# The filters' setup merged into the prologue's block, and the taps' small products in turns over TensorE's four row quarters

## The chip, the cores and the metric

The kernel runs on all 8 cores of one Trainium2 chip. Each core works on 2 of the 16 images and has the same program; no core talks to another. The metric is the device time of the slowest core in microseconds, the median over runs.

## What is computed

Four layers in a chain, each added to its input after a group norm (groups of 3 channels): x is [16, 96, 32, 32].

```python
x = x + L0(gn(x))   # a likelihood: four small per-channel matrices with tanh between them, at x-0.5 and x+0.5
x = x + L1(gn(x))   # a long convolution: a 55x55 kernel made by a small network, applied by FFT
x = x + L2(gn(x))   # a selective scan (state space) over 1024 pixels
x = x + L3(gn(x))   # an involution with 5x5 taps
```

What the change touches is made from parameters alone, ahead of the images' work:

```python
m = softplus(mats[i])                      # L0: weights of the four matrices
logits = einsum('coi,cin->con', m, logits) + biases[i]
logits = logits + tanh(factors[i]) * tanh(logits)
...
h = sin(f1 * (W1 @ z + b1))                # L1: z is [32, 55*55], W1 [32, 32]
h = sin(f2 * (W2 @ h + b2))
k = W3 @ h                                 # [96, 55*55]: the taps
k = k * (exp(-distance_map * abs(deltas)) + shift)
```

## The kernel before, in words

`program` (L2193) runs three blocks, each a set of five instruction streams (VectorE, ScalarE, TensorE, GpSimd, SyncE) with a barrier of all engines between blocks: `setup` (L221), `stage_a` (L378: L0 and the front of L1) and `stage_c` (the rest). Every engine's order is the order of the code; semaphores hold the streams together. `Chain.link` issues an instruction that counts up a semaphore and waits for it.

`setup` loads the filters' parameters (`pm`, `pf`, `pb`, `mask`), makes softplus on VectorE and ScalarE (Exp, Ln), and writes block-diagonal weights (`w2u`, `w3`, `w4`, and in `w2` the rows for the linear part). TensorE passes the offsets through the matrices in three groups of three small products (L318, L322, L326), each followed by an addition on VectorE that gives `c2`, `c3`, `c4`. SP issues the loads of the filters, of image 0 and of the L1 network (`MLP_LOADS`) here.

`stage_a` has turns -1, 0, 1, 2 (`turns`, L530). Turn 0 and turn 1 work on image 0 and 1 in 12 units each (`UNITS`): a tanh on ScalarE (`first`, L808), a product (`second` on TensorE, L902), tanh and a fused addition (L816, L589), and a third product (L909). Turn -1 is the prologue:

- VectorE: `signs` (L550 to L552), the statistics of image 0 (L360 to L363), the spread of the group means (L633 to L635), `angles(0)` with six operations for each of the two column parts (L561 to L568: a reduction of the angle modulo 2 pi), the guard (L641), the normalisation of image 0 (L646), `angles(1)`, and `taps` (L578), eight products of a PSUM bank with `decay`.
- ScalarE, `network`: Identity with scale and bias (L847), Sin (L851), and between the two layers the exponential of the decay (L855, 128x2640).
- GpSimd: distance times |delta| (L774, 128x2640), the inverse root for the norm (L769), the decay's shift (L780, 128x2640), then the preparation of L2's weights (L784 to L788).
- TensorE: layer 0's products (L955, 32x32 weights, one product in each quarter of rows and columns), the group sums (L922), layer 1's products (L955), the taps (L972). A tap product has 32 rows of one quarter `q`, 64 columns of one half `g`, and 48 columns of `w3t`; one bank takes 7 kernel rows of 2 products. The banks are filled one after the other, `n = 4 * i + q`, and each bank counts up `s_mlp_pe`.
- SP: the spectrum's matrices, image 1, `PREPARED_LOADS`, `REST_LOADS`, then, when image 0 is normalised, 15 copies that spread it over partitions (L747, L749).

Turn 0's first product waits for the mark `taps7` (L578's last). All in turn 0 and behind it follows from there.

## Time and profile before

| | us |
|---|---|
| median of 3 runs (lowest, highest) | 494.32 (494.06, 495.14) |
| the profiled execution | 495.07 |
| span of its slowest core, 6 | 493.3 |
| span of its quickest core, 4 | 489.6 |
| TensorE, VectorE busy in the span | 370.8, 378.6 |
| ScalarE, GpSimd busy in the span | 214.6, 204.7 |

An engine's busy time excludes waits for semaphores. PEclk is the TensorE clock granted by the chip, 1.00 for 2.4 GHz and 0.50 for 1.2 GHz. A timeline's line merges neighbouring instructions of one kind: the number behind x says how many. TensorE's records come two for each product of these 32-bit operands, so "x22" is 11 products. In brackets stands how long the engine was idle before, and what released it. The profile covers one execution; its slowest core is shown unless another is named.

### The profile page before, as it was taken

Reading aid. Unit: us, or ns where it says so; the run is one execution under the profiler, and the core shown is the slowest. Engines: PE = TensorE matmul, PEld = TensorE weight load, DVE = VectorE, ACT = ScalarE, POOL = GpSimd, SP = SyncE. Lnnn points to the kernel's source line nnn. Section 1 sums busy time; section 2 is a strip of 40 time slices with the busy share of each in tenths; the row PEclk is TensorE's granted clock in tenths of the full one; section 3 lists DMA queues with packets and bytes.
Section 4 is the critical chain, followed back from the end, with each engine's and each line's share of the span. In section 5 each row is a group of like instructions: output and inputs, shape, how many; then the busy total and the mean of one; then the engine's idle time right before and its main releaser. Section 6 shows DMA issues by size and latency. Waiting matters only on the chain.

```text
span 493.3 us, 4431 instructions; the slowest of 8 cores (489.6 to 493.3 us)
## 1 busy us (share of the span) xinstructions
PE 370.8 (75%) x1354; PEld 160.9 (33%) x1354; DVE 378.6 (77%) x460; ACT 214.6 (44%) x281; POOL 204.7 (42%) x320
## 2 busy tenths in 40 slices
PE   1417999978795987686498853779547998688886
PEld 1107543223231522232133211223124553235543
DVE  3766677778887403959997989879998999844994
ACT  3253688956510526247925883265932222011000
POOL 0461000100100000069589897184766999990000
PEclk9855799979978598595879976557767799799999
DMA  3770051400000001796279582592585962000600
GB/s 84 159 166 6 0 123 38 116 2 0 0 0 0 3 0 27 169 225 155 65 180 237 143 191 53 124 252 73 123 209 141 244 156 52 1 0 23 200 0 32
DMA packets 17344, 46.53 MB, mean 94 GB/s; under 512 B 5115, under 2 KB 6841, under 8 KB 17197
## 3 DMA queue, kind: packets, MB, share of 16 engines
q1 hardware_dynamic: 17321, 46.26, 39.1%
q8 instruction: 11, 0.18, 0.2%
q14 instruction: 12, 0.10, 0.1%
HBM read 30.45 MB, written 2.62 MB: 67 GB/s over the span
## 4 chain that ended last, share of the span: by engine, by line
PE 27%; DVE 24%; issue 6%; ACT 4%; DMA 2%; POOL 2%; SPq 1%; DVEq 0%; ACTq 0%; POOLq 0%
DVE delta_rows L2024 9%; PE spare L1677 6%; PE ysum L1581 4%; PE spare L1531 3%; PE spare L1592 3%; DVE late L1304 3%; PE ysum L1677 3%; DVE late L1368 3%; PE delta_rows L1696 2%; DMA late<-du_scratch 2%; DVE late L2024 1%; ACT delta_rows L1840 1%; DVE early L2049 1%; PE delta_rows L153 1%; DVE early L2055 1%
## 5 line engine op out<-in xcount | busy, mean ns | idle before, releaser
L1346 POOL TENSOR_TENSOR late<-late,early 128x256 f32<-128x256 f32 x192 | 124.5, 682 | 67.5 <-DMA late<-du_scratch 67.5
L1840 ACT ACTIVATE delta_rows<-delta_rows,w_nega 128x1024 f32<-128x1024 f32 x48 | 52.2, 1087 | 111.3 <-PE delta_rows L1696 111.2
L2024 DVE TENSOR_TENSOR_SCAN delta_rows<-delta_rows,late 128x1024 f32<-128x1024 f32 x38 | 86.9, 2288 | 15.5 <-ACT delta_rows L1840 9.3
L1696 PE MATMUL delta_rows<-dstk,w_sel 96*128 96x512 f32 x96 | 45.7, 562 | 40.7 <-DVE late L1368 31.7
L1368 DVE TENSOR_TENSOR late<-delta_rows,early 128x1024 f32<-128x1024 f32 x38 | 46.5, 1224 | 1.2
L1696 PEld LDWEIGHTS delta_rows<-dstk,w_sel 96*128 96x128 f32 x96 | 18.6, 229 | 74.7 <-DVE late L1368 41.1
L1368 POOL TENSOR_TENSOR late<-late,early 128x256 f32<-128x256 f32 x40 | 31.6, 820 | 26.8 <-DVE late L2024 26.8
L1581 PE MATMUL ysum<-late,w_ysel 128*32 128x512 f32 x192 | 42.6, 799 | 0.0
L1677 PE MATMUL spare<-late,w_eye 128*128 128x384 f32 x100 | 37.1, 517 | 4.5 <-POOL late L1304 4.3
L1304 DVE TENSOR_TENSOR late<-late 128x768 f32<-128x768 f32 x35 | 33.2, 990 | 0.0
L769 POOL TENSOR_TENSOR late<-late 96x1 f32<-96x1 f32 x4 | 2.2, 554 | 74.4 <-DVE late L641 74.4
L1304 POOL TENSOR_TENSOR late<-late 128x192 f32<-128x192 f32 x60 | 29.3, 519 | 3.9 <-DVE late L2129 3.9
L589 DVE SCALAR_TENSOR_TENSOR early<-early,late,h 96x512 f32<-96x512 f32 x24 | 17.7, 738 | 16.3 <-ACT early L816 16.2
L902 PE MATMUL h<-early,late 128*96 128x512 f32 x48 | 28.8, 685 | 0.6 <-DVE late L578 0.6
L1677 PE MATMUL ysum<-late,w_eye 128*128 128x384 f32 x76 | 26.0, 493 | 4.0 <-DVE late L2082 4.0
L909 PE MATMUL h<-early,late 96*96 96x512 f32 x48 | 26.7, 638 | 2.6 <-DVE early L589 2.6
L1677 PEld LDWEIGHTS spare<-late,w_eye 128*128 128x128 f32 x100 | 19.7, 201 | 18.0 <-POOL late L1304 5.2
L816 ACT ACTIVATE early<-h,late 96x512 f32<-96x512 f32 x24 | 16.3, 678 | 15.5 <-PE h L902 15.3
L2024 DVE TENSOR_TENSOR_SCAN late<-delta_rows,late 128x1024 f32<-128x1024 f32 x10 | 22.8, 2277 | 0.0
L597 DVE SCALAR_TENSOR_TENSOR late<-t,late,h 96x512 f32<-96x512 f32 x24 | 17.7, 739 | 2.6 <-ACT t L823 2.4
L514 POOL TENSOR_TENSOR late<-late 96x512 f32<-96x512 f32 x2 | 2.5, 1272 | 40.6 <-ACT late L837 40.6
L823 ACT ACTIVATE t<-h,late 96x512 f32<-96x512 f32 x24 | 16.3, 678 | 6.9 <-PE h L909 6.6
(266 smaller groups left out, 637.6 us busy)
## 6 DMA issues: line engine op xcount, KB each, us to landing
late<-du_scratch SPq DMA_DIRECT2D x48, 512.0 KB, 8.7
dstk<-early SPq DMA_DIRECT2D x16, 192.0 KB, 3.9
early<-late SPq DMA_DIRECT2D x21, 128.0 KB, 2.3
late<-late SPq DMA_DIRECT2D x4, 567.0 KB
early<-bc_scratch SPq DMA_DIRECT2D x4, 512.0 KB, 6.7
late<-late SPq DMA_DIRECT2D x4, 504.0 KB, 5.1
du_scratch<-early SPq DMA_DIRECT2D x4, 384.0 KB, 3.4
late<-late SPq DMA_DIRECT2D x2, 697.5 KB, 7.0
```

What stands on the lines that cost most here:

```text
L589: nc.vector.scalar_tensor_tensor(out=u2[k % 2][:], in0=t2[k % 2][:], scalar=env["tanh_f"][:, 3 + s:4 + s], in1=h2[k % 2][0:C], op0=ALU.mul ...
L597: nc.vector.scalar_tensor_tensor(out=u3[k % 6][:], in0=t3[k % 2][:], scalar=env["tanh_f"][:, 6 + s:7 + s], in1=h3[k % 2][:], op0=ALU.mult, ...
L902: nc.tensor.matmul(h2[k % 2][0:C], env["w2"][:, s, :], tin[par][side][:, s, half(h)], start=True, stop=True).then_inc(s_h2.sem, 1)
L909: nc.tensor.matmul(h3[k % 2][:], env["w3"][:, s, :], u2[k % 2][:], start=True, stop=True).then_inc(s_h3.sem, 1)
L1304: last = engine.tensor_tensor(tapped[(d * TAPS + n) % NP][:].rearrange("p (s h g) -> p s h g", s=SB, h=HEADS)[:, s:s + rows], xs[:, dj, di ...
L1346: last = engine.tensor_tensor(tile(b, q)[:, part], tile(b, q)[:, part], bst[par][:, part], ALU.mult)
L1368: last = engine.tensor_tensor(tile(img, q)[:, part], state(img, q)[:, part], cst[par][:, part], ALU.mult)
L1581: mm = nc.tensor.matmul(py[p, half(h)], env["ysel"][:, g % 4, :], tile(b, 3 * r + i)[:, half(h)], start=False, stop=(g % 4 == 3))
L1677: mm = nc.tensor.matmul(inv_sum(d, k), env["eye128"][:], tapped[(d * TAPS + n) % NP][:, k * SB * C // 2:(k + 1) * SB * C // 2], start=Fals ...
L1696: mm = nc.tensor.matmul(pd[q % 2][:, half(h)], sel, dstk[j][:, half(h)], start=True, stop=True)
L1840: nc.scalar.activation(pd[q % 2][:], pd[q % 2][:], ACT.Exp, scale=env["nega"][:, c * NG + g:c * NG + g + 1]).then_inc(s_da.sem, 1)
L2024: nc.vector.tensor_tensor_scan(state(img, q)[:], pd[q % 2][:], tile(img, q)[:], 0.0, ALU.mult, ALU.add).then_inc(s_h.sem, 1)
```

## The change

`setup` is removed as a block, and what it did is put into turn -1 of `stage_a`. The loads of the network go to ScalarE's own queue, in two groups, with semaphores of their own; `MORE_LOADS` and the filters' go to SP; image 1, `PREPARED_LOADS` and most of `REST_LOADS` are issued by SP in turn 0, behind the 15 copies of image 0. VectorE's turn -1 is written out in a new order. The two GpSimd products over the decay are cut into 8 parts each. ScalarE does the decay's exponential ahead of the first Sin. The tap products run over the four quarters in turn, kernel row by kernel row; VectorE waits for all four banks of a half. TensorE and ScalarE wait for the mark `filters`, which is behind the taps and the second layer's weights (`second_weights`), before turn 0.

```diff
-MLP_LOADS = ("gavg", "z4", "w1t", "w2t", "w3t", "sir", "dsh", "dist")
-PREPARED_LOADS = ("alog", "cw", "win", "sel_f", "perd")
+DECAY_LOADS = ("dsh", "dist")
+MLP_LOADS = ("z4", "w1t", "sir", "alog")
+MORE_LOADS = ("gavg", "w2t", "w3t")
+PREPARED_LOADS = ("cw", "win", "sel_f", "perd")
...
+FIRST_REST = ("fxj", "fxi", "finv", "fout", "eye128")
+REST_LOADS = FIRST_REST + ("inside", "ysel", "biasc", "wz", "wbc", "dd", "wout", "filt")
...
-def setup(nc, env, I):
...
+DECAY_PARTS = 8
...
+        offsets = [logit_all[1][0:C, 400 + 8 * i:406 + 8 * i] for i in range(3)]
...
                 def taps():
 
-                    v.wait_ge(s_decay, 2)
+                    v.wait_ge(s_decay, 2 * DECAY_PARTS)
                     for n in range(8):
                         us = tap_rows(n)
-                        v.wait_ge(s_mlp_pe, 5 + n)
+                        v.wait_ge(s_mlp_pe, 8 if n < 4 else 12)
...
+                if b < 0:
+                    decay_rates()
+                    absolute()
+                    v.wait_ge(x_in[f], 16)
+                    gn_statistics(nc, fc, g0, x[f], st0)
+                    softplus()
+                    group_spread(fc, g0, f, st0)
+                    phases()
+                    filter_blocks()
+                    guard(g0, f, st0)
+                    linear_blocks()
+                    normalise(g0, f, xg[:], x[f][:], st0).then_inc(g0["normed"].sem, 1)
+                    angles(0, 0)
+                    offset(0)
+                    angles(0, 1)
+                    offset(1)
+                    angles(1, 0)
+                    offset(2)
+                    angles(1, 1)
+                    taps()
+                    second_weights()
...
@@ gpsimd
-                    p.wait_ge(s_mlp_dve, marks["sir"])
-                    dist = mlp["dist"].unsqueeze(1).broadcast_to([128, CH, KK])
-                    nc.gpsimd.tensor_tensor(decay[:], dist, mlp["nabs"].unsqueeze(2).broadcast_to([128, CH, KK]), ALU.mult).then_inc(s_decay, 1)
+                    p.wait_ge(s_mlp_dve, marks["nabs"])
+                    for c in decay_parts():
+                        dist = mlp["dist"].unsqueeze(1).broadcast_to([128, CH // DECAY_PARTS, KK])
+                        nc.gpsimd.tensor_tensor(decay[:, c], dist, mlp["nabs"][:, c].unsqueeze(2).broadcast_to([128, CH // DECAY_PARTS, KK]), ALU.mult).then_inc(s_decay, 1)
...
@@ scalar, network
+                    for name in DECAY_LOADS:
+                        a.dma_start(mlp[name], I[name]).then_inc(decay_loaded, 16)
+                    for name in MLP_LOADS:
+                        a.dma_start(mlp[name], I[name]).then_inc(mlp_loaded, 16)
+                    filters()
+                    angles(0)
+                    a.wait_ge(s_decay, DECAY_PARTS)
+                    nc.scalar.activation(decay[:], decay[:], ACT.Exp).then_inc(s_exp, 1)
+                    a.wait_ge(mlp_loaded, 16 * len(MLP_LOADS))
+                    nc.scalar.activation(mlp["alog"], mlp["alog"], ACT.Exp).then_inc(s_exp, 1)
+                    sines(0)
+                    angles(1)
+                    sines(1)
+                    a.wait_ge(filter_loaded, 16 * 4)
+                    nc.scalar.activation(tf[:], pf[:], ACT.Tanh).then_inc(s_filter_act, 1)
+                    a.wait_ge(s_mlp_dve, marks["filters"])
...
@@ tensor
                     if layer == 0:
-                        t.wait_ge(env["mlp_loaded"], 16 * len(MLP_LOADS))
+                        t.wait_ge(mlp_loaded, 16 * len(MLP_LOADS))
+                        t.wait_ge(more_loaded, 16 * len(MORE_LOADS))
...
-                        for q in range(4):
-                            n = 4 * i + q
-                            if n == 7:
-
-                                t.wait_ge(s_mlp_dve, marks["taps0"])
-                            us = tap_rows(n)
-                            for r, u in enumerate(range(us.start, us.stop)):
-                                at_u = (u % QROWS) * KK
-                                for g in range(2):
...
+                        if i == 0:
+                            t.wait_ge(s_mlp_dve, marks["offset2"])
+                        else:
+
+                            t.wait_ge(s_mlp_dve, marks["taps0"])
+                        for r in range(TAPS_AT_ONCE):
+                            for q in range(4):
+                                n = 4 * i + q
+                                us = tap_rows(n)
+                                if us.start + r < us.stop:
+                                    at_u = ((us.start + r) % QROWS) * KK
+                                    for g in range(2):
...
                 if b < 0:
                     layer_product(0)
+                    group_sums(g0, 0, st0, "rows", 0, 12, "mean")
+                    group_sums(g0, 0, st0, "spread", 1, 16, "var")
+                    offset(0)
+                    layer_product(1)
+                    taps_product()
+
+                    t.wait_ge(s_mlp_dve, marks["filters"])
```

VectorE's stream between the first layer's angles and the second's, before (L561 to L568 are the angles, L641 the guard, L646 image 0's normalisation):

```order
L568 TENSOR_SCALAR early<-early 128x384
L641 TENSOR_SCALAR late<-spectrum_bank 96x1
L646 TENSOR_SCALAR late<-x_0,late 96x1024
L561 TENSOR_SCALAR early<-early 128x400
L562 TENSOR_SCALAR early<-early 128x400
L567 SCALAR_TENSOR_TENSOR early<-early 128x400 x3
```

The changed kernel around the normalisation (L624), with the guard (L619), the linear rows (L513 to L490), the first angles (L542 to L549) and an offset (L530):

```order
L619 TENSOR_SCALAR late<-spectrum_bank 96x1
L513 TENSOR_TENSOR early<-early 32x3x3 x3
L516 TENSOR_TENSOR early<-early 32x9
L517 TENSOR_TENSOR early<-early 32x9
L490 TENSOR_TENSOR late<-late,early 32x288
L624 TENSOR_SCALAR late<-x_0,late 96x1024
L542 TENSOR_SCALAR early<-early 128x400
L543 TENSOR_SCALAR early<-early 128x400
L548 SCALAR_TENSOR_TENSOR early<-early 128x400 x3
L549 TENSOR_SCALAR early<-early 128x400
L530 TENSOR_TENSOR late<-logits,late 96x6
```

The normalisation stood behind the first layer's two sets of angles and stands ahead of them now, and the offsets' additions, which were in `setup`, stand between the sets.

TensorE's tap products before, to the first unit (L902):

```order
L972 MATMUL h_1<-early 64x48 x14
L972 MATMUL logits<-early 64x48 x28
L972 MATMUL spectrum_bank<-early 64x48 x14
L972 MATMUL h_0<-early 64x48 x14
L972 MATMUL h_1<-early 64x48 x14
L972 MATMUL h_0<-early 64x48 x14
L972 MATMUL h_1<-early 64x48 x12
L902 MATMUL h_0<-early,late 96x512
```

And now, behind the last group of offset products (L996):

```order
L996 MATMUL logits<-late 32x2 x3
L1015 MATMUL h_1<-early 64x48 x2
L1015 MATMUL logits<-early 64x48 x4
L1015 MATMUL spectrum_bank<-early 64x48 x2
L1015 MATMUL h_1<-early 64x48 x2
L1015 MATMUL logits<-early 64x48 x4
```

Fourteen products in one bank, all from one quarter of rows, became two of each of four banks ("logits" is two banks), seven times over.

## Rows read from the trace of the kernel before

**Rows 1.** Cores: span and mean granted clock of core 4 and core 6.

```profile
core 4: 489.6 us, clock 0.861
...
core 6: 493.3 us, clock 0.820
```

**Rows 2.** Windows, core 6: length, busy us of each engine (instructions), PEclk, DMA share, GB/s.

```profile
26.40:41.30 14.90, 2.86 (x60) 2.39 (x58) 11.16 (x14) 5.70 (x8) 9.31 (x8) 0.50 0.58 133
55.00:60.00 5.00, 5.00 (x27) 2.98 (x25) 2.58 (x7) 4.10 (x8) 0.00 (x0) 1.00 0.00 0
```

**Rows 3.** Timeline of VectorE, core 6: start, us, instruction, idle before and releaser.

```profile
7.60 0.17 DVE L267 COPY late<-late 96x3 f32<-96x3 f32 x1
...
10.20 0.45 DVE L295 TENSOR_TENSOR late<-late 96x288 f32<-96x288 f32 x1
...
19.60 1.79 DVE L567 SCALAR_TENSOR_TENSOR early<-early 128x400 f32<-128x400 f32 x3
...
24.40 0.36 DVE L568 TENSOR_SCALAR early<-early 128x384 f32<-128x384 f32 x1
...
25.61 0.81 DVE L646 TENSOR_SCALAR late<-x,late 96x1024 f32<-96x1024 f32 x1 [0.66 <-POOL late L769]
29.75 4.20 DVE L561 TENSOR_SCALAR early<-early 128x400 f32<-128x400 f32 x1 [3.33 <-ACT early L847]
...
40.89 0.36 DVE L568 TENSOR_SCALAR early<-early 128x384 f32<-128x384 f32 x1
...
45.14 0.51 DVE L578 TENSOR_TENSOR late<-h,late 128x336 f32<-128x336 f32 x1 [0.60 <-PE h L972]
```

**Rows 4.** Timeline of ScalarE, core 6.

```profile
26.63 2.40 ACT L855 ACTIVATE late<-late 128x2640 f32<-128x2640 f32 x1
...
29.05 1.23 ACT L847 ACTIVATE early<-h,early 128x400 f32<-128x400 f32 x2
30.29 1.28 ACT L851 ACT_TABLE_LOAD   x1
38.32 0.54 ACT L851 ACTIVATE early<-early 128x400 f32<-128x400 f32 x1 [6.75 <-DVE early L568]
...
43.12 1.52 ACT L808 ACTIVATE early<-early,late 96x512 f32<-96x512 f32 x2
```

**Rows 5.** Timeline of GpSimd, core 6.

```profile
29.11 4.61 POOL L780 TENSOR_TENSOR late<-late,early 128x2640 f32<-128x2640 f32 x1 [3.53 <-ACT late L855]
```

**Rows 6.** Timeline of TensorE, core 6: the prologue, two units, and a later transform.

```profile
12.35 0.28 PE L326 MATMUL setup_bank<-late 96*32 96x2 f32 x6 [0.33 <-DVE late L299]
13.51 1.56 PE L955 MATMUL spectrum_bank<-early 32*32 32x400 f32 x8 [0.88 <-PEq L223]
14.82 1.53 PE L955 MATMUL h<-early 32*32 32x384 f32 x8
...
48.78 2.02 PE L902 MATMUL h<-early,late 128*96 128x512 f32 x2 [0.56 <-DVE late L578]
...
56.26 1.02 PE L902 MATMUL h<-early,late 128*96 128x512 f32 x2
...
154.32 1.08 PE L200 MATMUL logits<-early,late 64*32 64x512 f32 x12 [0.77 <-DVE early L192]
```

**Rows 7.** Timeline from 34.35 us: VectorE and GpSimd, core 6.

```profile
34.35 1.59 POOL L784 TENSOR_TENSOR w_wconv<-early 96x192 f32<-96x192 f32 x2
34.65 0.84 DVE L567 SCALAR_TENSOR_TENSOR early<-early 128x400 f32<-128x400 f32 x1
```

**Rows 8.** DMA issues to 60 us: how many, KB each, median us from issue to landing.

```profile
early<-in_cw SPq DMA_DIRECT2D x1, 288.0 KB, 4.6
...
early<-in_w3t SPq DMA_DIRECT2D x1, 48.0 KB, 3.8
```

**Rows 9.** Timeline of SP's queue, core 6: its eighth DMA, and two of the 15 copies.

```profile
4.00 0.43 SPq L335 DMA_DIRECT2D early<-in_w1t  x1
...
28.38 1.24 SPq L749 DMA_DIRECT2D early<-late  x2
```

More of the change, by code:

```diff
@@ new lines, in angles @@
+                def angles(layer, i):
+                    magic = 1.5 * 2.0 ** 23
+                    cols = MLP_PARTS[i]
+                    ang, turned = mlp["ang"][:, cols], mlp["turns"][:, cols]
+                    v.wait_ge(s_mlp_act, 4 * layer + i + 1)
+                    mc.link(nc.vector.tensor_scalar(turned, ang, 1.0 / (2.0 * np.pi), magic, ALU.mult, ALU.add))
+                    mc.link(nc.vector.tensor_scalar(turned, turned, -magic, None, ALU.add))
+                    rest = 2.0 * np.pi
+                    for part in range(3):
+                        piece = float(np.float32(rest)) if part == 2 else float((np.array(rest, np.float32).view(np.uint32) & np.uint32(0xFFFF0000)).view(np.float32))
+                        rest -= piece
+                        mc.link(nc.vector.scalar_tensor_tensor(out=ang, in0=turned, scalar=-piece, in1=ang, op0=ALU.mult, op1=ALU.add))
+                    mc.link(nc.vector.tensor_scalar(ang, ang, -3.1415925, 3.1415925, ALU.max, ALU.min))
+                    mark(f"angle{layer}{i}")
```

281 lines of the change are left out of this document (125 added, 156 removed).

## The prediction

> **What bounds the kernel now.** I read the cores first: the slowest spans 493.3 us and the quickest 489.6 us [rows 1]. The profiled execution took 495.07 us, 1.8 us more than the span of its slowest core and 0.75 us more than the median of 494.32 us. The sum below is made against 495.07 us, and the 0.75 us is taken off at its end. About 0.2% (1 us) is what a measurement of this kernel can tell from no change.
>
> The windows come next, on core 6 [rows 2]. From 26.40 to 41.30 us TensorE is busy for 2.86 us of 14.9, while VectorE has 11.16 us: the prologue is a chain of small things on VectorE and its partners. From 55 us on TensorE is busy without a pause. The units of the two images start at 48.78 us [rows 6]. Since all of image 0's units wait for that point, a prologue that is shorter by so much should move everything behind it, if nothing there has a date of its own. So the question is the date of that first L902 matmul.
>
> Then the timelines. VectorE's chain is: setup's blocks, the statistics, two pairs of angle reductions, eight tap products [rows 3]. The gaps in it are filled by ScalarE [rows 4]: the exponential of the decay (2.40 us, 26.63 us) stands between the two layers. GpSimd is the other partner [rows 5]: its second decay product runs from 29.11 to 33.72 us, 4.61 us, and in that time one TENSOR_SCALAR of 128x400 on VectorE takes 4.20 us, where a sibling takes 0.36 us (24.40 us), and it ends when GpSimd's does [rows 3, 5]. So VectorE's SBUF operations and GpSimd's exclude each other. The Trainium skill says the same (SBUF — State Buffer, on engine ports: the shared pair is an exclusive lock, held for the whole instruction); by that, the trace agrees, with the 4.20 us. What decides here is what happens with short instructions on both sides [rows 7]: at 34.65 us a SCALAR_TENSOR_TENSOR of VectorE takes 0.84 us instead of 0.60 (1.79 us for three), and two GpSimd products of 96x192 take 1.59 us together. They take turns, one by one, and neither gets the port twice.
>
> **The change, part by part.** I date the new prologue step by step, on core 6's clock.
>
> *The loads.* setup goes, and with it the end of its block, for which TensorE's first product waits until 13.51 us [rows 6]. By the changed semaphores that product waits for z4 and w3t instead. w3t is now SP's eighth DMA; the eighth was issued at 4.00 us [rows 9]. Its landing took 3.8 us in the trace, that of the larger cw 4.6 us [rows 8]. ScalarE issues six loads of its own beside SP's, dsh, dist and z4 first. About 1.0 MB is wanted by then, as before, only asked for sooner, and so I take 8.3 us for the last arrival (7.8 by w3t's row, 8.6 by cw's). No row shows a DMA issued by ScalarE; six issues at SP's 0.43 us [rows 9] and a little between them end at 3.6 us, before the filters' parameters are there (mask, SP's fifth, is issued at 2.6 us), so they cost nothing unless they are over twice as long.
>
> *First products and norm.* The eight products of layer 0 took 2.84 us (13.51 to 16.35 us) [rows 6]: done at 11.15. The softplus steps (some 2.6 us of latency between VectorE and ScalarE, with a table load inside) and the statistics run before that, from 6.5 us, hidden behind the loads and the products. Then mean sums 0.4, spread 0.5, phases 0.4: 12.45 us. Behind them VectorE does the blocks it did in setup between 7.60 and 10.20 us, 2.6 us, then 0.15 for the guard and 0.81 for the normalisation (25.61 us in the trace): 16.0 us. So image 0 is normalised at 16.0 instead of 26.42 us. SP's fifteen spreading DMAs (1.24 us for two [rows 9], 9.3 us) then end at 25.4 us and are landed long before a unit wants them.
>
> *First angles.* Six operations are three of 0.60 and three of 0.36 with 0.03 between them, 3.0 us, and there are two sets: 6.0 us [rows 3]. With the offset's 0.2 us they would end at 22.2 us. But ScalarE, free at 13.7 us after the two Identity steps, loads a table (1.28 us) and does the exponential (2.40 us): 17.4 us. From there GpSimd adds the shift in eight parts of 4.61/8 = 0.58 us, in the midst of the angles. By the taking of turns each part holds up one VectorE operation, less the 0.04 us between two: 8 x 0.53 = 4.2 us. So 26.4 us. That is the disputed term: below is 0 (parts fall only into gaps), above is 4.6 us. I take 4.2, since [rows 7] show turns on exactly such operations. That is no less than the undivided product cost L561 (3.8 us): the splitting alone gives nothing here.
>
> *Second angles.* Sin 0.54, Identity 0.68 with their handoffs 0.1 (the table is there already, and the exponential is no longer between the layers): 27.7 us. Six operations 3.0, offset 0.2, six more 2.97: 33.9 us. The preparation of wconv on GpSimd comes now when cw, win and sel have landed, and these are issued behind the spreading, by 27.9 us, and land some 4.6 us later [rows 8]: 32 us. Three or four of its products meet the last angles, at 0.84 - 0.60 = 0.24 us each, and 1.1 us in all with the handoffs. Last angle: 35.0 us, against 41.25 us in the trace (40.89 + 0.36). So far 6.25 us are won.
>
> *Taps.* Before, 110 products (220 matmuls) run bank by bank; VectorE's tap at 45.14 us takes 0.51 us and had stood idle for 0.60 [rows 3], so a bank of 14 products takes 1.11 us, that is 39.8 ns a matmul. The changed order asks four quarters in turn, each with its own bank and its own rows. That this can run side by side is shown twice [rows 6]: L955's first four quarters (13.51 us, eight matmuls in 1.56 us) and L200, where two row halves times three column strips, in two banks, put twelve matmuls of 512 columns into 1.08 us. How quickly pairs of weights and product can follow, no row of such a stream shows. The ends are 39.8 ns (no gain) and a quarter of it, 10 ns (all four quarters at once). L326, the nearest in size, does six in 0.28 us, of which I put 0.18 down to the latency of one: 18 to 20 ns for a pair. I take 18 ns.
> The first half (56 products) is hidden behind the last angles, which are over 3 us long; only at 39.8 ns, with 4.5 us, would it come out behind them, by about 1 us. The second half starts 0.7 us after the last angle (Sin, and tap 0 read), takes 108 x 18 ns = 1.95 and 0.25 us of latency: 2.9. By the new waits VectorE's last four taps begin only then: 2.0 us, and the second layer's weights behind them 0.45 (10.20 us [rows 3]): 5.4. New here is that ScalarE's first unit waits for that too, where it was done by 44.64 us before [rows 4]: 0.8 + 0.1. The units start 6.3 us after the last angle: 41.3 us. In the trace it was 48.78 - 41.25 = 7.5 us. Gain 1.2 us. Without the turns 2.9 would be 5.25, and the first half 0.95 late: 3.3 us more. So the turns bring 3.3 us, of which the new waits take back 2.1.
> The Trainium skill speaks against the turns (TensorEngine Tiling, Instruction Overhead: each matmul has some 60 cycles of overhead). At 1.2 GHz that is 50 ns; the trace already has 39.8 ns at that level (the units' first pair of matmuls, right behind the taps, takes 2.02 us, a pair at 56.26 us 1.02 [rows 6]), so it does not hold as a floor here, but as a rival it stands below.
>
> *Sum.* 48.78 - 41.3 = 7.5 us. The loads, SP's later x[1], GpSimd's later preparation (done near 36 us, wanted by image 1's spreading, in the middle of turn 0) have slack of over 10 us, so nothing is taken off for them. 495.07 - 7.5 = 487.6; less 0.75: **486.9 us**.
>
> **The rivals.**
> 1. *The decay's parts do not hold VectorE up.* For it: parts are short, and ScalarE gives VectorE a gap of 1.3 us between the layers. Against: [rows 7]. Gain 7.5 + 4.2 = 11.7 us: 482.7 us.
> 2. *The turns of rows give nothing*, the change does not do what it says: 39.8 ns stays (an issue limit, or one path for all weights). For it: the taps' own 39.8 ns is the quickest long stream that I read. Against: L200. 3.3 us less: 490.2 us. By the skill's 60 cycles the result would be this one.
> 3. *The start is starved.* Two queues ask for 1 MB and the transforms at once; if the last of the early loads lands at 11 us, 2.7 us are lost: 489.6 us.
> 4. *TensorE stays at 1.2 GHz into the units: slower than before.* Place: from the first L902 on. Before, its pair costs 2.02 us at first and 1.02 us when warm, and the granted clock is 1.00 from 55 us on, on core 6, with TensorE busy for 5.00 of 5 us [rows 2], so each us of this stretch at the low clock costs about a half. With a quieter prologue the rise could come later. The gain is eaten when it comes over 15 us later than before; at 20 us: 486.9 + 10 = 497 us. Against: the units alone fill TensorE, as they did in the trace when the clock rose.
>
> **How the numbers follow.** My forecast 0.53, rival 1 0.15, rival 2 0.18, rival 3 0.10, rival 4 0.04. The first four are all faster by over 0.2%: 0.93 with a little of the forecast's tail taken off. Within 0.2%: 0.03. Slower: 0.04. The range: down to rival 1's 482.7, upward past rival 2's 490.2 by 0.8 us for clock differences, of which cores 4 and 6 show 3.7 us in one execution [rows 1]: 482.5 to 491.0 us. Outside are rival 4 and combinations such as a late start with useless turns.
>
> **What would show it.** The first unit's matmul (L902 before) at 41.3 us (36.5 to 44 us for the rivals); the normalisation of 96x1024 at 15.2 us; layer 0's products begin at 8.3 us; VectorE's angle operations of the first layer at some 1.1 us instead of 0.37 and 0.6 while GpSimd's eight 128x330 parts run; the last four taps starting 2.9 us after the last angle (over 5 by rival 2). If the units start at 41 us and the span does not follow, the fault is in the assumption that the rest moves along: then a DMA or a low clock behind 50 us took it back.

## The result, and the profile after

After the change the kernel takes 486.88 us (median of four runs, 486.37 to 488.15). The kernel before, timed beside it, has a median of 494.32 us without its one disturbed (slow) execution of four, which took 512.73 us. The ratio of the two is 0.985, 7.4 us less, 95% interval 0.9822 to 0.9877. The forecast was 486.9 us.

The profiled execution took 486.67 us. Its slowest core is 1, and all rows of the kernel after are of it. Where a mean over the eight cores is given, it was read from each core's own timeline. "Core 1" and the like are always of one profiled execution. Cores (span and mean granted clock):

```profile
core 1: 484.9 us, clock 0.852
...
core 6: 477.2 us, clock 0.839
```

The cores lie 7.7 us apart. In the profiled execution of the kernel before it was 3.7 us [rows 1], but that one was unusually even: 37 other executions of that kernel show 4.7 to 8.5 us, the four of the changed one 7.6 to 9.5. VectorE's timeline (start, us, instruction, idle before and releaser):

```profile
9.03 0.76 DVE L475 SCALAR_TENSOR_TENSOR early<-late 128x36 f32<-128x36 f32 x1 [1.58 <-DMA late<-in_mask]
...
11.91 0.68 DVE L482 TENSOR_TENSOR early<-early 128x36 f32<-128x36 f32 x1
...
13.55 0.15 DVE L611 COPY late<-spectrum_bank 96x1 f32<-96x1 f32 x1
...
16.76 0.81 DVE L624 TENSOR_SCALAR late<-x,late 96x1024 f32<-96x1024 f32 x1
...
22.97 3.00 DVE L548 SCALAR_TENSOR_TENSOR early<-early 128x384 f32<-128x384 f32 x3
26.01 0.78 DVE L549 TENSOR_SCALAR early<-early 128x384 f32<-128x384 f32 x1
...
31.90 1.74 DVE L548 SCALAR_TENSOR_TENSOR early<-early 128x384 f32<-128x384 f32 x3
33.68 0.36 DVE L549 TENSOR_SCALAR early<-early 128x384 f32<-128x384 f32 x1
...
37.74 1.70 DVE L559 TENSOR_TENSOR late<-h,late 128x336 f32<-128x336 f32 x4 [1.92 <-PE h L1015]
39.36 0.45 DVE L523 TENSOR_TENSOR late<-late 96x288 f32<-96x288 f32 x1
```

The chain is that of [rows 3], 7.2 us earlier at the last angle. Three SCALAR_TENSOR_TENSOR operations of 128x384 take 3.00 us at 22.97 and 1.74 us at 31.90: the first three ran while GpSimd was at work. GpSimd's timeline:

```profile
7.61 5.62 POOL L778 TENSOR_TENSOR late<-early 128x330 f32<-128x330 f32 x8 [6.34 <-DVE early L461]
...
19.30 7.27 POOL L785 TENSOR_TENSOR late<-late,early 128x330 f32<-128x330 f32 x8 [3.21 <-ACT late L875]
33.72 2.42 POOL L789 TENSOR_TENSOR w_wconv<-early 96x192 f32<-96x192 f32 x4 [7.15 <-DMA w_perd<-in_perd]
```

The shift, 4.61 us in one piece [rows 5], takes 7.27 us in eight. TensorE's timeline:

```profile
10.01 1.56 PE L982 MATMUL spectrum_bank<-early 32*32 32x400 f32 x8 [10.01 <-DMA early<-in_w3t]
...
12.78 0.48 PE L948 MATMUL spectrum_bank<-late,w_gavg 96*96 96x1 f32 x2
...
34.73 1.10 PE L1015 MATMUL h<-early 32*64 32x48 f32 x52 [1.22 <-ACT early L864]
36.55 1.16 PE L1015 MATMUL h<-early 32*64 32x48 f32 x56 [0.71 <-issue]
40.80 1.99 PE L928 MATMUL h<-early,late 128*96 128x512 f32 x2 [3.10 <-ACT early L813]
```

Three things are to be seen: the first product waits for w3t until 10.01 us; the second half of the taps is broken by 0.71 us in which the engine waited for nothing that the profile shows; and the first unit comes at 40.80 us instead of 48.78 [rows 6], released by ScalarE. DMA issues (KB, median us from issue to landing), after:

```profile
early<-in_z ACTq DMA_DIRECT2D x1, 392.0 KB, 6.1
...
early<-in_w3t SPq DMA_DIRECT2D x1, 48.0 KB, 5.9
```

w3t took 3.8 us before [rows 8]. More was under way by then: these are the first 10 us, of core 6 of the kernel before and of core 1 after.

```profile
DMA packets 1744, 1.04 MB, mean 104 GB/s; under 512 B 1520, under 2 KB 1520, under 8 KB 1744
...
DMA packets 2891, 1.52 MB, mean 152 GB/s; under 512 B 2238, under 2 KB 2667, under 8 KB 2891
```

And the DMA traffic of the one microsecond from 34.00 to 35.00 us, ahead of the break:

```profile
DMA packets 231, 0.16 MB, mean 162 GB/s; under 512 B 47, under 2 KB 230, under 8 KB 230
## 3 DMA queue, kind: packets, MB, share of 16 engines
q1 hardware_dynamic: 230, 0.15, 53.2%
q8 instruction: 1, 0.02, 5.7%
```

One packet of 16 KB is instructions, among 230 of data. That became the last question below.

### The profile page after: what moved, and what is told of

It reads as the page before. It is cut to its first block, busy times and chain, and to the rows that moved or that the text cites. A ratio compares the mean times of both kernels' runs of the same rounds, so it can differ in the third digit from the quotient of the medians.

```text
span 484.9 us, 4434 instructions; the slowest of 8 cores (477.2 to 484.9 us)
## 1 busy us (share of the span) xinstructions
PE 365.9 (75%) x1354; PEld 156.2 (32%) x1354; DVE 375.1 (77%) x460; ACT 212.2 (44%) x279; POOL 208.0 (43%) x334
## 3 DMA queue, kind: packets, MB, share of 16 engines
q1 hardware_dynamic: 16457, 45.75, 37.8%
## 4 chain that ended last, share of the span: by engine, by line
PE 28%; DVE 26%; issue 6%; ACT 4%; DMA 2%; POOL 2%; SPq 0%; DVEq 0%; ACTq 0%; POOLq 0%
DVE delta_rows L2070 9%; PE spare L1723 6%; PE ysum L1627 4%; PE spare L1577 4%; PE spare L1638 3%; DVE late L1350 3%; DVE late L1414 3%; PE ysum L1723 3%; PE delta_rows L1742 2%; DMA late<-du_scratch 1%; DVE late L2070 1%; ACT delta_rows L1886 1%; DVE early L2095 1%; PE delta_rows L156 1%; DVE early L2101 1%
## 5 line engine op out<-in xcount | busy, mean ns | idle before, releaser
L1742 PEld LDWEIGHTS delta_rows<-dstk,w_sel 96*128 96x128 f32 x96 | 19.0, 233 | 74.1 <-DVE late L1414 40.7
L1350 DVE TENSOR_TENSOR late<-late 128x768 f32<-128x768 f32 x35 | 33.2, 990 | 0.0
L928 PE MATMUL h<-early,late 128*96 128x512 f32 x48 | 28.8, 684 | 3.1 <-ACT early L813 3.1
L567 DVE SCALAR_TENSOR_TENSOR early<-early,late,h 96x512 f32<-96x512 f32 x24 | 17.7, 738 | 17.2 <-ACT early L821 17.0
L575 DVE SCALAR_TENSOR_TENSOR late<-t,late,h 96x512 f32<-96x512 f32 x24 | 17.7, 739 | 2.6 <-ACT t L828 2.4
```

The costliest lines, as they stand in the source:

```text
L567: nc.vector.scalar_tensor_tensor(out=u2[k % 2][:], in0=t2[k % 2][:], scalar=env["tanh_f"][:, 3 + s:4 + s], in1=h2[k % 2][0:C], op0=ALU.mul ...
L928: nc.tensor.matmul(h2[k % 2][0:C], env["w2"][:, s, :], tin[par][side][:, s, half(h)], start=True, stop=True).then_inc(s_h2.sem, 1)
L1350: last = engine.tensor_tensor(tapped[(d * TAPS + n) % NP][:].rearrange("p (s h g) -> p s h g", s=SB, h=HEADS)[:, s:s + rows], xs[:, dj, di ...
L1742: mm = nc.tensor.matmul(pd[q % 2][:, half(h)], sel, dstk[j][:, half(h)], start=True, stop=True)
```

## The experiments

The means over eight cores of each profiled execution, in us. "Last angle" is the start of the last L549 (L568 in the kernel before), "tail" the time from there to the start of the first unit. "Late" is the idle time put down to issue inside the taps' products, over cores 0 to 7.

| kernel | layer 0 starts | last angle | first unit | tail | late, us by core | median us | ratio (95%) |
|---|---|---|---|---|---|---|---|
| before | 13.4 | 40.8 | 48.7 | 7.9 | none | | |
| after | 9.7 | 33.3 | 40.0 | 6.7 | 1.6 1.6 1.1 - - - 0.5 1.0 | 486.88 | 0.985 (0.9822, 0.9877) |
| a1_banks | 9.9 | 33.4 | 45.1 | 11.7 | 0.9 on each | 491.44 | 0.9918 (0.9905, 0.9932) |
| a2_one_part | 10.1 | 35.8 | 42.3 | 6.5 | - - 0.5 - - 0.6 - - | 489.11 | 0.9876 (0.9861, 0.9892) |
| a3_no_shift | | 30.35 | 38.65 | 8.3 | 5.4 2.6 2.6 3.7 4.8 2.6 3.1 4.8 | 484.88 | 0.9795 (0.9776, 0.9813) |
| a4_gate | | 33.6 | 40.3 | 6.7 | 3.3 3.3 2.7 1.1 2.7 1.6 3.2 2.1 | 485.85 | 0.9811 (0.9798, 0.9824) |
| t1_turns_only | 13.4 | 40.8 | 45.6 | 4.8 | none | 491.53 | 0.9932 (0.9915, 0.9949) |
| b1_loads | 9.7 | 33.2 | 39.8 | 6.6 | 1.8 0.2 - - 0.8 - 2.0 0.2 | 486.15 | 0.9827 (0.9811, 0.9843) |
| b2_early | 9.7 | 33.3 | 38.8 | 5.5 | 1.3 0.2 0.7 0.6 1.3 1.3 1.8 - | 485.56 | 0.9825 (0.9806, 0.9844) |
| b3_all | 9.7 | 33.25 | 39.05 | 5.8 | 2.3 0.6 1.9 3.1 1.1 - 0.2 1.9 | 485.41 | 0.9807 (0.9783, 0.9831) |
| c1_rest_late | | 33.4 | 39.6 | 6.3 | only core 2: 0.5 | 485.93 | 0.9817 (0.9796, 0.9837) |
| c2_early_rest_late | | 33.3 | 38.2 | 4.9 | only core 4: 0.2 | 484.24 | 0.9786 (0.9773, 0.9800) |
| c3_no_shift_rest_late | | 30.05 | 37.8 | 7.8 | 2.6 3.1 3.2 0.9 4.2 2.0 3.7 2.6 | 483.75 | 0.9772 (0.9755, 0.9788) |
| d1_all_late | 9.9 | 30.2 | 36.3 | 6.1 | none | 482.85 | 0.9755 (0.9737, 0.9774) |

"Late" adds the two lists of TensorE, products and weight loads, which overlap, so it can be up to twice the time lost. The 0.9 us on each core of a1_banks is of the weight loads alone and lies between the two halves, where TensorE waits for VectorE's first tap anyway.

### What do the turns bring, and what the merge?

**a1_banks**: the changed kernel with the taps bank by bank.

```diff
-                        for r in range(TAPS_AT_ONCE):
-                            for q in range(4):
+                        for q in range(4):
+                            for r in range(TAPS_AT_ONCE):
```

> The changed kernel with the tap products bank by bank again, all else as changed. Theory (the four quarters really run side by side): back to 39.8 ns a matmul; the first half of 112 matmuls takes 4.4 us instead of 1.9 and comes out 2 us behind the last angle, the second half takes 4.3 us instead of 3.0; the first unit's matmul moves from 40.8 to about 44.7 us and the time rises by 3 to 4 us, to 490 or 491 us. Rival (the turns do nothing, or what they bring hides behind the new waits): first unit at 40.8 us, time unchanged within 0.5 us.

TensorE's timeline of a1_banks, core 1, second half:

```profile
37.64 4.86 PE L1015 MATMUL h<-early 32*64 32x48 f32 x108 [0.80 <-DVE late L559]
```

108 matmuls take 4.86 us, 45 ns each with the latency of the last; in turns they take 1.91 us (c1_rest_late, below), 17.7 ns. The first half is slower too, and VectorE's timeline of a1_banks shows that it is not hidden:

```profile
36.98 0.51 DVE L559 TENSOR_TENSOR late<-h,late 128x336 f32<-128x336 f32 x1 [2.76 <-PE spectrum_bank L1015]
...
42.54 1.70 DVE L559 TENSOR_TENSOR late<-h,late 128x336 f32<-128x336 f32 x4 [3.81 <-PE h L1015]
```

So the first unit comes 5.1 us later (45.1 against 40.0) and the kernel takes 4.6 us more by the medians, 3.4 us by the ratios. The rival "turns of rows give nothing" is out. The edit changes the quarter of rows and the PSUM bank from one product to the next together, so which of the two makes the speed is not separated here.

**t1_turns_only**: the kernel before with the turns and their waits, and nothing else.

```diff
-                        v.wait_ge(s_mlp_pe, 5 + n)
+                        v.wait_ge(s_mlp_pe, 8 if n < 4 else 12)
...
-                        for q in range(4):
-                            n = 4 * i + q
-                            if n == 7:
...
+                        if i == 1:
+                            t.wait_ge(s_mlp_dve, marks["taps0"])
+                        for r in range(TAPS_AT_ONCE):
+                            for q in range(4):
+                                n = 4 * i + q
```

> The kernel before, with the tap products in turns over the quarters and VectorE's waits by halves, and nothing of the merge. Theory: the first half is done before VectorE's last angle (41.25 us), the second starts at 42 us and takes 1.7 to 2.4 us; the last four taps begin at 44 us, end at 46 us; first unit's matmul at 46.1 us instead of 48.78 us, 2.7 us less time, 492 us. Rival (turns alone are worth nothing without the merge, since VectorE's eight taps bound it): 48 us or later, under 0.7 us.

TensorE's timeline of t1_turns_only, core 1:

```profile
41.99 1.90 PE L972 MATMUL h<-early 32*64 32x48 f32 x108 [1.09 <-ACT early L851]
45.69 2.02 PE L902 MATMUL h<-early,late 128*96 128x512 f32 x2 [1.80 <-DVE late L578]
```

No break, and a tail of 4.8 us instead of 7.9: the turns alone bring 3.1 us of the prologue, and the ratio 0.9932 is 3.4 us. In the merged kernel the same turns are worth 5.1 us. The difference is in what they are compared with. In the kernel before, VectorE takes each bank as soon as it is filled ([rows 3]: 0.60 us idle, 0.51 us of work, again and again), so that most of its taps hide behind TensorE. a1_banks keeps the changed kernel's waits by halves: VectorE idles for 2.76 us until all four banks of the first half are there, for 3.81 us more before the second, and does its last four taps behind that. So a1_banks is not "the merge alone", and its 3.6 us (48.7 to 45.1) are the merge less what the coarser waits cost with slow taps. Given the turns, the merge brings 5.5 us (45.6 to 40.0). The merge with the waits bank by bank was not run.

### What does GpSimd's neighbourhood cost?

**a2_one_part**: the decay's two products in one part each.

```diff
-DECAY_PARTS = 8
+DECAY_PARTS = 1
```

> DECAY_PARTS = 1: both GpSimd products over the decay undivided. Theory as in the prediction (splitting gives nothing, the port is blocked for the same sum): first unit within 0.7 us of 40.8 us, time unchanged. Rival (an undivided product holds VectorE for longer than eight parts do, and the first one now meets the softplus operations too): the first product, from 7.6 to 12.2 us, holds the filters' first operation and all behind it, the norm comes about 1 us later; the second costs 3.8 us instead of 3.3; first unit at 42.3 us, 1.5 us more.

GpSimd's timeline of a2_one_part, core 1, and under it VectorE's:

```profile
8.32 4.61 POOL L778 TENSOR_TENSOR late<-early 128x2640 f32<-128x2640 f32 x1 [7.05 <-DVE early L461]
...
21.11 4.64 POOL L785 TENSOR_TENSOR late<-late,early 128x2640 f32<-128x2640 f32 x1 [3.21 <-ACT late L875]
```

```profile
9.69 3.30 DVE L475 SCALAR_TENSOR_TENSOR early<-late 128x36 f32<-128x36 f32 x1 [1.52 <-DMA late<-in_mask]
...
14.63 0.20 DVE L482 TENSOR_TENSOR early<-early 128x36 f32<-128x36 f32 x1
...
20.09 6.09 DVE L548 SCALAR_TENSOR_TENSOR early<-early 128x400 f32<-128x400 f32 x3
```

An undivided product holds up one VectorE operation until it ends: L475 takes 3.30 us (0.76 beside short parts), and the three L548 6.09 us where three cost 1.79. That is 4.3 us for the shift; in eight parts it is 3.3 us, added up over the held-up operations (2.21 - 1.79, 0.79 - 0.37, 0.70 - 0.35, 0.78 - 0.36, 3.00 - 1.74, 0.78 - 0.36; the middle ones are of the same timeline). On the mean of the cores, the normalisation is 1.3 us later (17.7 against 16.4; 0.4 of it the loads), the last angle 2.5 us later, the first unit 2.3. The time is 2.2 us more by the medians and 1.3 by the ratios, whose intervals overlap a little. The split gains something, against my step "the splitting alone gives nothing here".

**a3_no_shift** leaves out the shift of the decay, the second of GpSimd's two products.

```diff
-                    v.wait_ge(s_decay, 2 * DECAY_PARTS)
+                    v.wait_ge(s_exp, 1)
...
-                    for c in decay_parts():
-                        shift = mlp["dsh"][:, CH:2 * CH][:, c].unsqueeze(2).broadcast_to([128, CH // DECAY_PARTS, KK])
-                        nc.gpsimd.tensor_tensor(decay[:, c], decay[:, c], shift, ALU.add).then_inc(s_decay, 1)
```

> Leaves out the addition of the shift to the decay (GpSimd's second product in eight parts), so the taps are not the reference's. Theory (the turns at the shared port are on the path): VectorE's first angles take 6.0 instead of 9.3 us, first unit 3.3 us earlier, at 37.5 us, and 3 us less time, 483.5 to 484 us. Rival (VectorE would have waited for something else, the sine's table or the second layer's product): under 1 us.

The last angle is 2.9 us earlier (33.3 to 30.35), so the contention is real and sits where it was put, and rival 1 is out; but the first unit is only 1.35 us earlier. TensorE's timeline of a3_no_shift, core 1, shows what took the rest:

```profile
33.37 1.16 PE L1012 MATMUL h<-early 32*64 32x48 f32 x56 [1.21 <-issue]
```

The break in the second half of the taps has grown from 0.71 to 1.21 us on this core, and from 0.3 to 1.8 us on the mean of the eight. That is nearly all of the 1.6 us that did not arrive. The gain of one step is given back in the next.

### What is ScalarE's gate worth?

**a4_gate**: ScalarE starts its first unit when the offsets are there, not when the second layer's weights are.

```diff
-                    a.wait_ge(s_mlp_dve, marks["filters"])
+                    a.wait_ge(s_mlp_dve, marks["offset2"])
```

> ScalarE waits for the mark offset2 instead of filters before its first unit. Theory (the new wait of ScalarE is on the path, 0.8 us for one tanh and its handoff): first unit's matmul at 39.9 us, 0.9 us earlier, time 486 us. Rival (TensorE's own wait for filters and its weights hide it): no change in either.

ScalarE's timeline of a4_gate, core 1, and under it TensorE's:

```profile
36.64 1.50 ACT L813 ACTIVATE early<-early,late 96x512 f32<-96x512 f32 x2
```

```profile
38.00 1.16 PE L1015 MATMUL h<-early 32*64 32x48 f32 x56 [1.55 <-issue]
41.31 2.02 PE L928 MATMUL h<-early,late 128*96 128x512 f32 x2 [2.15 <-DVE late L523]
```

ScalarE's tanh is off the path (in the kernel after it started at 39.84 us), as VectorE's L523 now releases the first unit. But the break is 1.55 us here, and the first unit comes at 40.3 us on the mean, not earlier than 40.0. In the profiled execution the break ate what the gate gave; why it is longer here, with the same loads, is open. The median is 1.0 us lower than the change's, and the two intervals just touch, so the gate's own worth is not shown by this run.

### Can the prologue be shortened?

**b1_loads** orders SP's loads by their date of need and lets layer 0's products start without gavg, w2t and w3t; **b2_early** makes the second layer's weights before the last angles, so that only the taps stand ahead of the units; **b3_all** is both.

```diff
-                    sp.dma_start(x[0][:], I["x"][0]).then_inc(x_in[0], 16)
...
+                    sp.dma_start(x[0][:], I["x"][0]).then_inc(x_in[0], 16)
                     for name in MORE_LOADS:
...
-                        t.wait_ge(more_loaded, 16 * len(MORE_LOADS))
...
                     layer_product(0)
+                    t.wait_ge(more_loaded, 16 * len(MORE_LOADS))
```

> The changed kernel; SP loads the filters' four parameters ahead of image 0, and TensorE waits for gavg, w2t, w3t behind layer 0's products. Theory (the loads' order is on the path: mask landed at 9.0 us and w3t at 9.9 us): the filters' first operation starts at 5 us, layer 0's products at 8.5 us; the normalisation and the first unit come 1 to 2 us earlier, 39 to 40 us. Rival (the DMA engines are full, what is asked for earlier only pushes image 0 back): x lands later by as much, first unit within 0.4 us of 40.8 us.

Three views of b1_loads, core 1: TensorE's timeline, VectorE's, and DMA issues.

```profile
9.76 1.56 PE L981 MATMUL spectrum_bank<-early 32*32 32x400 f32 x8 [9.76 <-DMA early<-in_alog]
```

```profile
7.12 0.47 DVE L475 SCALAR_TENSOR_TENSOR early<-late 128x36 f32<-128x36 f32 x1 [2.57 <-DMA late<-in_mask]
...
13.12 0.15 DVE L611 COPY late<-spectrum_bank 96x1 f32<-96x1 f32 x1 [1.76 <-PE spectrum_bank L948]
```

```profile
early<-in_w1t ACTq DMA_DIRECT2D x1, 16.0 KB, 5.1
...
early<-in_alog ACTq DMA_DIRECT2D x1, 12.0 KB, 6.6
```

The new order did what it could: mask came 1.9 us earlier, and softplus with it. But the first product starts at 9.7 us on the mean, as before the edit, so VectorE, done sooner, stands idle for 1.76 us until the sums behind that product are there. TensorE now waits for alog, the last of ScalarE's loads. Layer 0 does not use alog; it counts up the same semaphore as z and w1t, which TensorE does use and which had landed by 7.3 us. So this run does not show that the order of the loads is worth nothing. It shows that the loads which it moved were not the ones that held the first product. A counter for z and w1t alone was not tried.

```diff
                     offset(1)
+                    second_weights()
                     angles(1, 0)
...
                     taps()
-                    second_weights()
+                    mark("filters")
```

(with the Tanh for these weights moved in among ScalarE's first sines, and the gate of a4_gate).

> The changed kernel with the tanh of the factors between the first layer's two sines (ScalarE idle there for 4.9 us), the second layer's weights on VectorE ahead of the second angles (it waits there for 0.97 us), and ScalarE's wait at offset2. Theory: 0.9 us for the gate and 0.45 us for the weights, first unit at 39.4 us, time 485.5 us. Rival (two more table loads delay the second sine): up to 1 us lost there, no gain over the gate alone.

> Both of the two before together. Theory: the gains are on one chain and add up: first unit at 37.5 to 38.5 us, time 484 us. Rival: the norm comes earlier, but the decay's exponential and GpSimd's eight parts then meet VectorE later in the chain, and under half of the loads' part is left.

b2_early has its first unit at 38.8 us, 1.2 earlier, and is 1.3 us faster by the medians (the intervals overlap). b3_all adds nothing to that in the prologue (39.05 us), as b1_loads had nothing to add.

### Where does the break in the taps come from?

It is there in after, a3 and a4, and not in before and t1, where SP's loads are over when the taps run: in t1_turns_only an instruction packet of 16 KB comes between 39 and 40 us and is the only packet of that microsecond. The theory: the packet of instructions that TensorE needs for the taps comes over the same DMA engines as the data (the instruction and the data packets share that microsecond above), and queues among the data. **c1_rest_late** holds SP's last eight loads of constants back until the taps are done; **c2_early_rest_late** is b2_early with that; **c3_no_shift_rest_late** is a3_no_shift with that (it leaves out the decay's shift too).

```diff
+                    sp.wait_ge(s_mlp_dve, marks["filters"])
                     for name in REST_LOADS[len(FIRST_REST):]:
```

> The changed kernel; SP issues its eight last loads (inside, ysel and so on, 0.5 MB) only when the mark filters is reached, some 10 us later. In the trace a piece of the instruction stream (16 KB, queue 8) is fetched at 34 to 35 us, amid those loads, and TensorE then stands still in the second half of the taps, for nothing to 0.8 us in the changed kernel and 1.5 us with the earlier gate. Theory (instructions come late because their transfer shares the DMA engines with these loads): no idle stretch put down to issue within the taps on any core, 6.3 us from the last angle's start to the first unit on every core (it was 6.3 to 7.1), mean of the first unit's date 39.6 instead of 40.0 us, time 0.5 us less. Rival (TensorE cannot take such short products faster): the gaps stay.

> The kernel with the early tanh, early second weights and gate, and the eight last loads behind the mark filters. Theory: 5.1 us from the last angle to the first unit on every core, mean date 38.4 instead of 38.8 us, 485 us. Rival: as with the loads where they were.

> Leaves out the shift of the decay (the taps are not the reference's) and issues the eight last loads behind the mark filters. Theory (of the 3.0 us that VectorE won without the shift, 1.6 were lost again to late instructions): first unit at 36.8 us on the mean of the cores instead of 38.6 us, so that the whole 3 us reach it; time 483.5 us. Rival (another wait behind the angles): 38.6 us stays.

TensorE's timelines of c1_rest_late, then c2_early_rest_late, then c3_no_shift_rest_late, all core 1:

```profile
35.14 1.91 PE L1016 MATMUL h<-early 32*64 32x48 f32 x108 [1.21 <-ACT early L865]
```

```profile
35.34 1.90 PE L1017 MATMUL h<-early 32*64 32x48 f32 x108 [1.64 <-ACT early L868]
```

```profile
34.13 1.16 PE L1013 MATMUL h<-early 32*64 32x48 f32 x56 [1.48 <-issue]
38.38 1.99 PE L926 MATMUL h<-early,late 128*96 128x512 f32 x2 [3.09 <-ACT early L811]
```

In c1 and c2 the break is gone on nearly all cores. In c3 it stays. There the taps run 3 us earlier, and image 1 and the prepared loads, which c3 does not hold back, are still in flight. That left two readings: the loads, or the early date itself. **d1_all_late** tells them apart: c3 with the wait moved ahead of image 1's load (it leaves out the shift as well).

```diff
+                    sp.wait_ge(s_mlp_dve, marks["filters"])
                     for i in range(1, B):
                         sp.dma_start(x[i][:], I["x"][i]).then_inc(x_in[i], 16)
                     for name in PREPARED_LOADS:
...
-                    sp.wait_ge(s_mlp_dve, marks["filters"])
```

> This run leaves out the decay's shift, as the two kernels without it did, and SP asks for image 1, the prepared weights and the rest of the constants only when the taps' weights are done (mark filters), so that no load of its own is under way from the end of the spreading copies to about 37 us. Theory: TensorE's stall inside the taps is an instruction transfer (queue 8, 16 KB) that shares the DMA engines with the data loads. Then the idle time that is put down to issue inside the second half (0.9 to 4.2 us on the cores of the kernel without the shift and with the late rest) falls to under 0.3 us on at least six of eight cores, and the first unit comes 6.0 to 6.6 us after the last angle, as in c1_rest_late, at 36.3 to 36.9 us on the mean of the cores (37.8 in c3). Rival: the stall belongs to the early date of the taps (the transfer is only asked for at a fixed point and takes its time whatever else runs): then the distance stays at 7 us or more and the idle time over 1.5 us on most cores. The time gains by the first theory the 1.0 to 1.5 us of the prologue against c3's 483.75 us, 482.3 to 483 us, unless GpSimd's preparation of the second layer's weights, now from about 42 us, makes something of turn 0 wait; by the rival it stays at 483.5 to 484 us.

TensorE's timeline of d1_all_late, core 1, and under it its DMA traffic from 29.00 to 30.00 us:

```profile
31.64 1.90 PE L1013 MATMUL h<-early 32*64 32x48 f32 x108 [1.21 <-ACT early L862]
...
36.64 1.99 PE L926 MATMUL h<-early,late 128*96 128x512 f32 x2 [3.10 <-ACT early L811]
```

```profile
DMA packets 1, 0.02 MB, mean 16 GB/s; under 512 B 0, under 2 KB 0, under 8 KB 0
## 3 DMA queue, kind: packets, MB, share of 16 engines
q8 instruction: 1, 0.02, 7.8%
```

The instruction packet has the DMA engines for itself, the break is gone on all eight cores, at the same early date, and the first unit comes 1.5 us earlier than in c3 (36.3 against 37.8), as the theory asked. The median fell by 0.9 us (the intervals overlap).

The dates of the single DMA packets, in the traces of all eight cores, say how. In t1_turns_only and d1_all_late the 16 KB packet starts 1.0 to 1.6 us after the first tap and takes 0.9 to 1.4 us. In the kernel after, a3, a4 and c3 it starts 1.5 to 4.4 us after the first tap, and still takes only 0.9 to 1.9 us. So it starts late; it is not slow. And wherever there is a break, in any of these kernels, TensorE goes on 1.2 to 1.7 us after the packet has ended: in the kernel after, core 1, the packet runs from 34.16 to 35.07 us, and TensorE goes on at 36.55. The profile does not say whose instructions a packet holds, but a break that always ends so soon behind this one was waiting for it. A packet that is late by little does no harm, as in the kernel after on cores 3, 4 and 5 (1.5 to 1.9 us after the first tap).

c2_early_rest_late computes all that the reference does and is the quickest of those: 484.24 us, ratio 0.9786 (0.9773 to 0.9800), an interval wholly below that of the change. d1's placing of the wait in c2 was not tried.

## Why the prediction was right in its sum and wrong in several of its steps

The forecast of 486.9 us met 486.88. Not all of its steps met the trace as well; errors of both signs cancelled, and that they did to 0.02 us is luck. By core 1 of the kernel after:

- **The loads.** Predicted start of layer 0's products 8.3 us, measured 10.01: +1.7. I had priced the last landing with w3t's 3.8 us; it took 5.9. My reason, "about 1.0 MB, as before, only asked for sooner", left out that SP now asks for the transforms' matrices at once, from 4.46 us on, where before the end of `setup` held them back: 1.52 MB had moved by 10 us instead of 1.04. Whether these bytes or the second queue lengthened the landings, no run separates. This was the term of rival 3 (11 us), and the truth lay between. ScalarE's issues, which no row before showed, took 0.41 to 0.46 us each, as SP's.
- **Softplus "hidden behind the loads and the products".** This held, by a small margin. The normalisation starts 6.75 us behind the first product; 6.9 was predicted. VectorE waited for mask until 9.03 us, and beside GpSimd's first eight parts its small operations took 0.60 to 0.76 us: L481, L482 and L484 lost 1.4 us together against the 0.12, 0.20 and 0.20 us that they take in a2_one_part, where GpSimd is done. I had priced this turn taking for the second product and not for the first. But TensorE's mean sums (L948), which VectorE needs next, ended at 13.26 us, and VectorE was there (L611) at 13.55: all but some 0.3 us was covered. b1_loads confirms it: softplus was done sooner there, VectorE then stood idle before L611, and the normalisation came only 0.1 us earlier (16.25 against 16.35 us, mean of the cores).
- **The shift among the angles.** Predicted 4.2 us, from eight full meetings; measured 3.3, 0.41 for each part instead of 0.53. The Trainium skill (SBUF — State Buffer, on engine ports) calls the lock exclusive for the whole instruction. This trace agrees for short and long instructions: L475's 3.30 us in a2_one_part end within 0.1 us of GpSimd's first product. And "the splitting alone gives nothing" was wrong: it gains 1.0 us here and about 1 us more at the first product.
- **The second angles.** 7.25 us (26.79 to 34.04) against 8.6. The 1.1 us for wconv's products are absent: GpSimd started them at 33.72 us, since their loads landed late.
- **The taps.** Predicted 18 ns a matmul, measured 15 to 18 (110 in the first half started within 1.63 us; 108 with their latency in 1.91). But the last four taps began 3.7 us after the last angle, not 2.9: 0.71 us of it is the break, which I had not foreseen; without it (c1_rest_late) it is 2.6. On core 6, where the profile has the clock of this stretch, the taps ran at the low level, 0.50:

```profile
30.00:33.00 3.00, 1.94 (x112) 1.78 (x112) 2.83 (x7) 0.47 (x1) 0.63 (x2) 0.50 0.98 239
```

  The 60 cycles for a matmul that the Trainium skill gives (TensorEngine Tiling (Array Packing), Instruction Overhead) would be 50 ns at this level (1.2 GHz), an estimate by that page. The measured 15 ns between starts contradict it as a floor where the products take turns.
- **The turns' worth.** 3.3 us predicted, 5.1 measured as the difference to a1_banks: there 45 ns a matmul, not 39.8, and a first half that ends 2.8 us late at VectorE, not 0.95.
- **The rest moves along.** It did. The first unit is 8.7 us earlier on the mean of the cores, and the mean core of all executions is 8.5 us shorter: 490.1 us over 37 executions of the kernel before, 481.7 over the four after. The time is that of the slowest core, and this gained less: 7.8 us by the same spans (493.1 to 485.3), 7.4 by the ratio. So the forecast's 7.5 us is 1.2 short of the first unit's gain on the mean core, and agrees with the time because the slowest core gained less than the mean one.

What sets the cores apart in turns 0 and 1 is the clock. From the first L928 to the last (L902 before), a core takes 73.9 to 75.6 us or 77.0 to 78.7 us, in every profiled execution. Here is the kernel after from 98 to 104 us, core 6 (74.1 us) and core 1 (78.3 us); the number before DMA's share is the granted clock:

```profile
98.00:104.00 6.00, 4.51 (x17) 1.61 (x16) 5.50 (x8) 3.57 (x6) 0.94 (x3) 1.00 0.00 0
...
98.00:104.00 6.00, 6.00 (x11) 2.58 (x12) 3.65 (x9) 2.07 (x3) 0.39 (x1) 0.50 0.01 4
```

On core 6 the clock rose 3.5 us after the first unit and stayed; on core 1 it rose after 5.6 us and fell again from 97.6 to 104.4 us, where pairs of L928 take 2.00 us. In the 112 core traces of these kernels, that stretch is as long as the time at the low clock in it, halved, plus 71.7 to 72.5 us. Where the profile has no clock before the first rise, it is taken as low there, since the first pairs take 2 us. This is rival 4 in small. As the slowest core counts, one core of eight with the long form keeps it in the time. In the profiled executions seven cores had it before, all but core 4, and five after, all but cores 0, 2 and 6. What chooses the cores is open.

Added up to the first unit: the loads +1.7, from there to the normalisation -0.15, the first angles with the normalisation -1.2 (10.03 us against 11.2; 0.9 of it the contention), the second angles -1.35, the taps +0.8, and from the last four taps to the first unit -0.35 (3.06 us against 3.4): -0.5 us, 40.8 instead of 41.3.

## What to carry to other kernels

Here small matrix products that share a quarter of TensorE's rows and a PSUM bank ran one by one; the same products in turns over the four quarters, each quarter with its own bank, ran 2.5 times as fast. What that is worth depends on who waits: 3.1 us against a kernel in which VectorE took each bank as it was filled, 5.1 us against one in which it waited for four. Loads that nobody needs yet can delay an engine that has all its data, by standing ahead of its instructions: an "issue" gap inside a long row of short instructions, with a 16 KB instruction packet amid data packets just ahead of it, is to be tried with later loads. A semaphore that several loads share makes its waiters wait for the last of them, also for one that they do not use. And when a prediction comes out in its sum, compare the dated steps: here errors of +1.7 and +0.8 us were paid by four of the other sign.

## What the runs showed of the hardware

- **Instruction transfers compete with data.** With no loads beside it, a 16 KB instruction packet caused no stall on any core of t1_turns_only and d1_all_late. Amid loads of data it started up to 4.4 us after the first tap instead of 1.0 to 1.6 us, and TensorE stood still for 0.2 to 2.6 us within 108 short matmuls (0.7 to 1.55 us on core 1 of four kernels).
- **Turn taking has a price on both sides.** Eight products of 128x330 beside VectorE took 7.27 us, where the one of 128x2640 took 4.64, and VectorE lost 3.3 us to them.
- **Asking sooner is not landing sooner by as much.** z was issued at 1.67 us instead of 3.53 and landed at 7.8 instead of 8.0, beside 0.5 MB more in the first 10 us.
- **Products in turns.** 45 ns a matmul bank by bank, 15 to 18 ns in turns, for 32x64 weights and 48 columns, at a granted clock of 0.50.
- **The low clock costs half of its time.** From the first L928 to the last it took 74.1 us on a core whose clock rose after 3.5 us and stayed up, and 78.3 us on one where it rose after 5.6 us and fell for another 6.8 us in the middle.
